# Output chunks turned, added and stored inside the last LSTM stage instead of behind it

## The edit

In iterations 1 to 3 of stage 5, the 8 chunks of the iteration before are turned. This happens in four places of an iteration (`TURN_AT`), between the input products and the hidden-state products of the units (step, stream) (1,1), (2,0), (2,1) and (3,0), two chunks at a time. They go into the f and o banks of the other stream, once ScalarE has read that stream's gates. VectorE adds the two chunks after the hidden state of the unit before, and the other stream's next input products for the gates f and o wait for these additions. Behind the stage only the last 8 chunks are left: four in stream 0's banks, added between the cell state and the hidden state of the last unit, and four in stream 1's banks. VectorE's loop over the 4 iterations of this stage is unrolled, TensorE's has its first iteration written out. The stores and ScalarE's program stay as they are.

```diff
+TURN_AT = {(1, 1): 0, (2, 0): 2, (2, 1): 4, (3, 0): 6}
+TURNS = 8
...
+            def turn_back(c, j):
+                for b in range(CB):
+                    at = c * CB + b
+                    dst = bank[j][:, b * N:(b + 1) * N]
+                    mm(dst, H16[:, bass.ds(at * (2 * N), N)], ident16[:, 0:N], stop=False)
+                    last = mm(dst, H16[:, bass.ds(at * (2 * N) + N, N)], ident16[:, N:2 * N], start=False)
+                last.then_inc(h_turned, 1)
...
-                with pe.Fori(0, L['iters']) as it:
+                def lstm_products(it, prev=None):
...
+                                lent = (s, 0) if a == 1 else (s - 1, 1)
+                                if prev is not None and lent in TURN_AT and gi in (F_, O_):
+                                    pe.wait_ge(result_ready, prev * TURNS + (TURN_AT[lent] + gi - 1))
...
+                            if prev is not None and (s, a) in TURN_AT:
+                                drained = unit_offsets(1 - a, s if a == 1 else s - 1)[1] + GATES
+                                pe.wait_ge(gate_ready, it * L['gates'] + (L['gates0'] + GATES_AHEAD + drained))
+                                for n in range(2):
+                                    turn_back(prev * TURNS + (TURN_AT[s, a] + n), 4 * (1 - a) + 2 + n)
...
-            def turn_back(c, j, read):
-                if read is not None:
-                    pe.wait_ge(result_ready, read)
-                for b in range(CB):
-                    at = c * (2 * CB) + (j * CB + b)
-                    dst = bank[j][:, b * N:(b + 1) * N]
-                    mm(dst, H16[:, bass.ds(at * (2 * N), N)], ident16[:, 0:N], stop=False)
-                    last = mm(dst, H16[:, bass.ds(at * (2 * N) + N, N)], ident16[:, N:2 * N], start=False)
-                last.then_inc(h_turned, 1)
-            pe.wait_ge(h_ready, UNITS - PLAN[5]['units'] + H_AHEAD)
-            pe.wait_ge(gate_ready, PLAN[5]['gates0'] + PLAN[5]['iters'] * PLAN[5]['gates'] + GATES_AHEAD)
-            for j in range(2):
-                turn_back(0, j, None)
-            with pe.Fori(1, NB // CB // 2) as c:
-                for j in range(2):
-                    turn_back(c, j, c * 2 + (j - 1))
+                if z < 5:
+                    with pe.Fori(0, L['iters']) as it:
+                        lstm_products(it)
+                else:
+                    lstm_products(0)
+                    with pe.Fori(0, L['iters'] - 1) as prev:
+                        lstm_products(prev + 1, prev)
+            gates_end = PLAN[5]['gates0'] + PLAN[5]['iters'] * PLAN[5]['gates'] + GATES_AHEAD
+            for a in range(2):
+                pe.wait_ge(gate_ready, gates_end - (1 - a) * GATES)
+                pe.wait_ge(h_ready, UNITS - (1 - a) + H_AHEAD)
+                for j in range(4):
+                    turn_back(NB // CB - TURNS + (4 * a + j), 4 * a + j)
...
+                def add_turned(c, j):
+                    chunk_ = X[:, bass.ds(c * CW, CW)]
+                    dve.wait_ge(h_turned, c + 1)
+                    D.tensor_tensor(chunk_, chunk_, bank[j][:, :], ALU.add).then_inc(result_ready, 1)
+                def add_pair(prev, s_, a):
+                    for n in range(2):
+                        add_turned(prev * TURNS + (TURN_AT[s_, a] + n), 4 * (1 - a) + 2 + n)
+                def last_steps(it, prev):
+                    for s_ in range(p):
+                        for a in range(2):
+                            cell_state(it, a, s_)
+                            if prev is not None and s_ == p - 1 and a == 1 and prev == L['iters'] - 2:
+                                for j in range(4):
+                                    add_turned(NB // CB - TURNS + j, j)
+                            hidden_state(it, a, s_)
+                            produced = (s_, 1) if a == 0 else (s_ + 1, 0)
+                            if prev is not None and produced in TURN_AT:
+                                add_pair(prev, *produced)
...
+                else:
+                    for it in range(L['iters']):
+                        last_steps(it, it - 1 if it > 0 else None)
+            for j in range(4, 8):
+                add_turned(NB // CB - TURNS + j, j)
 _INS = ['x', 'adj', 'L0_gnn_W1', 'L0_gnn_b1', 'L0_gnn_W2', 'L0_gnn_b2', 'L1_gnn_Wg0', 'L1_gnn_bg0', 'L1_gnn_Wg1',
```

More of the change, by code:

```diff
@@ L1337, in _ @@
                 L, p = PLAN[z], PERIOD[z]
[L1338 to L1373, removed]
-                    else:
@@ new lines, in cell_state @@
+                def cell_state(it, a, s_):
+                    u, g, pr = unit_offsets(a, s_)
+                    gates0 = L['gates0'] + GATES_AHEAD + g
+                    i_, g_, f_, o_ = (unit(t, z) for t in gate_slot[a])
+                    c_ = unit(c_slot[a], z)
+                    dve.wait_ge(gate_ready, it * L['gates'] + (gates0 + 2))
+                    if s_ == 0:
+                        D.tensor_tensor(c_, i_, g_, ALU.mult).then_inc(c_ready, 1)
+                        return
+                    D.tensor_tensor(i_, i_, g_, ALU.mult).then_inc(cell_prod, 1)
+                    dve.wait_ge(gate_ready, it * L['gates'] + (gates0 + 3))
+                    D.tensor_tensor(f_, f_, c_, ALU.mult).then_inc(cell_prod, 1)
+                    dve.wait_ge(cell_prod, it * (2 * L['prods']) + 2 * (L['prods0'] + pr + 1))
+                    D.tensor_tensor(c_, i_, f_, ALU.add).then_inc(c_ready, 1)
@@ new lines, in hidden_state @@
+                def hidden_state(it, a, s_):
+                    u, _, _ = unit_offsets(a, s_)
+                    dve.wait_ge(tanh_ready, it * L['units'] + (L['units0'] + u + 1))
+                    o_, tanh_ = unit(gate_slot[a][O_], z), unit(tanh_slot(a, p), z)
+                    if s_ < p - 1:
+                        hi, lo = (unit(h_slot[a][:, k * CW:(k + 1) * CW], z) for k in range(2))
+                    else:
+                        hi, lo = (windows(z, it, a, p - 1, k) for k in range(2))
+                    product = unit(gate_slot[a][F_], z)
+                    stt(product, o_, LO_SCALE, tanh_, ALU.mult, ALU.mult).then_inc(product_ready, 1)
+                    dve.wait_ge(product_ready, it * L['units'] + (L['units0'] + u + 1 + H_AHEAD))
+                    D.tensor_scalar(hi, product, 1.0 / LO_SCALE, None, ALU.mult).then_inc(hi_ready, 1)
+                    dve.wait_ge(hi_ready, it * L['units'] + (L['units0'] + u + 1))
+                    stt(lo, hi, -LO_SCALE, product, ALU.mult, ALU.add).then_inc(h_ready, 1)
@@ L1375, in _ @@
+                if p == 1:
+                    with dve.Fori(0, L['iters']) as it:
+                        cell_state(it, 0, 0)
+                        cell_state(it, 1, 0)
+                        hidden_state(it, 0, 0)
+                        hidden_state(it, 1, 0)
+                elif z < 5:
+                    with dve.Fori(0, L['iters']) as it:
                         for s_ in range(p):
                             for a in range(2):
-                                cell_state(a, s_)
```

## What the kernel has to compute

```python
h = relu(layernorm(x))
h = relu(adj @ (h @ Wg0 + bg0))
h = relu(adj @ (h @ Wg1 + bg1))
for p in 1..4:                          # windows of p nodes
    wins = h[:, :nw*p].reshape(B*nw, p, H)
    last = lstm_last(Wih[p-1], Whh[p-1], bih[p-1], bhh[p-1], wins)   # gates i, f, g, o; p steps
    h[:, (i+1)*p - 1] = last            # written back, the next p reads it
return x + h
```

## Baseline

| what | value |
|---|---|
| median of 3 runs (lowest to highest) | 1373.78 us (1373.56 to 1374.36) |
| profiled execution: its time, its span | 1375.05 us, 1373.3 us |
| TensorE matmul busy | 1134.8 us, 83% of the span |
| VectorE busy | 1088.1 us, 79% |
| ScalarE busy | 811.5 us, 59% |
| written to HBM | 8.39 MB |
| first turned chunk added / end of the span | 1329.57 us / 1373.3 us |

### One profiled run, no edit

One profiled execution on the slowest core, in us unless ns is written; L12 is line 12 of the kernel. 1 busy time (PEld: TensorE's weight loads), 2 busy tenths in 40 slices (PEclk: granted clock), 3 DMA queues, 4 the chain that ended last, 5 costly groups with the idle time before them and its releaser, 6 DMA issues.

```text
span 1373.3 us, 21711 instructions
## 1 busy us (share of the span) xinstructions
PE 1134.8 (83%) x5298; PEld 753.7 (55%) x5298; DVE 1088.1 (79%) x4252; ACT 811.5 (59%) x2043; POOL 170.5 (12%) x477
## 2 busy tenths in 40 slices
PE   5888888877653666359999999989999998999987
PEld 4666676666542555357878874433333444444445
DVE  6888888888999999748875558877777777677774
ACT  2344444444632666102257778877789998998840
POOL 4333333333450000012200000000000000000000
PEclk9999999999999667559999999999999999999985
DMA  8200000000000000000000000000000000000016
GB/s 242 75 1 1 1 1 1 1 1 1 1 1 0 0 0 0 0 1 0 0 1 0 0 0 0 0 0 0 0 0 0 0 0 0 1 0 0 0 47 198
DMA packets 23036, 19.90 MB, mean 14 GB/s; under 512 B 788, under 2 KB 17848, under 8 KB 22968
## 3 DMA queue, kind: packets, MB, share of 16 engines
q1 hardware_dynamic: 22968, 19.22, 5.0%
HBM read 10.83 MB, written 8.39 MB: 14 GB/s over the span
## 4 chain that ended last, share of the span: by engine, by line
PE 39%; DVE 39%; ACT 13%; issue 7%; DVEq 1%; ACTq 0%; DMA 0%; POOL 0%; POOLq 0%
PE bank L664 39%; DVE work L921 14%; ACT work L628 7%; DVE step_cols L921 3%; DVE step_cols L1028 2%; ACT work L636 2%; DVE work L1095 2%; ACT work L492 2%; DVE work L1097 2%; DVE work L1020 1%; DVE work L1346 1%; DVE H L1365 1%; DVE work L1352 1%; DVE work L1350 1%; DVE work L1023 1%
## 5 line engine op out<-in xcount | busy, mean ns | idle before, releaser
L664 PE MATMUL bank<-work 128*128 128x1 f32 (+46 forms) x1050 | 294.1, 412 | 76.3 <-DVE work L921 52.7
L664 PEld LDWEIGHTS bank<-work 128*128 128x128 f32 x1050 | 244.1, 321 | 128.3 <-DVE work L921 114.3
L921 DVE SCALAR_TENSOR_TENSOR work<-work 128x12 f32<-128x12 f32 (+5 forms) x718 | 241.7, 366 | 80.0 <-ACT work L636 75.9
L628 ACT ACTIVATE work<-bank,bias_cols,sign_tmp 128x512 f32<-128x512 f32 (+2 forms) x364 | 248.1, 757 | 16.2 <-PE bank L664 15.8
L664 PE MATMUL bank<-work,split_weights 128*128 128x512 f16 (+2 forms) x768 | 173.2, 373 | 6.5 <-DVE work L1365 5.2
L664 PEld LDWEIGHTS bank<-work,split_weights 128*128 128x128 f16 x768 | 72.9, 99 | 98.5 <-DVE work L1365 11.8
L492 ACT COPY work<-bank 128x128 f32<-128x128 f32 (+63 forms) x127 | 27.2, 214 | 156.2 <-PE bank L664 156.2
L636 ACT ACTIVATE work<-work 128x512 f32<-128x512 f32 (+2 forms) x132 | 81.1, 619 | 55.6 <-DVE work L1352 29.0
L921 DVE SCALAR_TENSOR_TENSOR work<-work,step_cols 128x1 int32<-128x1 int32 x252 | 56.2, 223 | 51.5 <-ACT step_cols L495 46.9
L664 PE MATMUL bank<-H,split_weights 128*128 x336 | 79.7, 387 | 8.9 <-ACT work L628 6.8
L664 PE MATMUL bank<-pack_tile,split_weights 128*128 128x512 f16 x360 | 82.5, 379 | 5.2 <-ACT work L628 5.2
(11 more groups left out here) (316 smaller groups left out, 2224.1 us busy)
## 6 DMA issues: line engine op xcount, KB each, us to landing
out_dram<-X SPq DMA_DIRECT2D x32, 256.0 KB, 2.3
w<-in_L_gnn_W_dram SPq DMA_DIRECT2D x2, 64.0 KB
wg<-in_L_gnn_Wg_dram SPq DMA_DIRECT2D x2, 64.0 KB
X<-in_x_dram SPq DMA_DIRECT2D x8, 0.5 KB, 10.9
adj_s<-in_adj_dram SPq DMA_DIRECT2D x1, 64.0 KB, 2.0
bias_rows<-in_L_gnn_b_dram SPq DMA_DIRECT2D x2, 0.5 KB
bias_rows<-in_L_gnn_bg_dram SPq DMA_DIRECT2D x2, 0.5 KB
bias_rows<-in_L_gnn_bih_dram SPq DMA_DIRECT2D x1, 8.0 KB
```

The costliest lines, as they stand in the source:

```text
L628: A_.activation(unit(gate_slot[a][gi], z), unit(bank[4 * a + gi], z), GATE_FUNC[gi], bias=bias_cols[:, c:c + 1], scale=1.0 if p == 1 else ...
L664: return T.matmul(dst, lhsT, rhs, start=kw.get("start", True), stop=kw.get("stop", True))
L921: return D.scalar_tensor_tensor(dst, in0, scalar, in1, op0, op1)
```

## Timing with the edit

The kernel now needs 1.7% less time.

The changed kernel takes 1350.21 us (median of 4 runs, 1350.13 to 1352.05) against 1373.89 us, a ratio of 0.983 with a 95% interval of 0.9819 to 0.9842: 23.7 us less.

A forecast was written before the change was run, and what follows sets the result against it. TensorE was taken to bound stage 5, and turning at the half clock the tail behind it. 12.6 + 2.1 + 8.4 - 43.5 = -20.4 us gave 1353.4 us; with new waits 1354 us was expected, range 1350 to 1363 us.

The forecast's parts named there:

- The price inside the stage: Stage 5, TensorE without room: twelve pairs of chunks at 1.05 us each at the full clock add 12.6 us.
- VectorE has 10 idle us in 44, the additions should fit: Stage 5: twelve additions of 1.4 us fit VectorE's idle time, as a unit gets longer by the pair.
- At the half clock it is the turning that sets the pace: Old 43.5 us tail, clock 0.50: TensorE, busy 32.9 of 38 us, sets the pace, not the stores at 69%.
- The tail of 8.4 us behind the last hidden state: Kernel's end: four turns 4.8 us, an addition 0.7, then 2.9 to the end; 8.4 us instead of 43.5.
- The milder rival: Stage 5: computed addresses hold small matmuls to 2.6 us a pair, 18 us more, about 1372 us; no separate chance given.
- The strongest rival: Stage 5: pairs break TensorE's dense sequence, clock drops to 0.50, costing 62 us, some 1415 us; slower 0.03.
- The last hidden state 2.1 us later: Stage 5's end: four additions of 0.69 us take 2.8 us where the tanh took 0.6, delaying it about 2.1 us.

## Afterwards

### Why the prediction was right, and where its steps missed

The forecast was 1354 us, in a range of 1350 to 1363; measured were 1350.21 us, inside the range by 0.2 us. The main cause is the one named: work that stood alone behind the LSTM now runs beside it. From the last hidden state to the end of the kernel 43.5 us became 7.6, and the price was 12.05 us in the last stage and 1.1 us in its last unit. Going by the medians, 23.7 us were won. The stores are a needed part of the overlap: with turning and additions left inside the stage but all 32 stores held until the last addition, the kernel took 1379.2 us, more than the 1373.9 of the kernel before. With nothing moved and only the last loop of turns written out, so that its addresses are constants, it took 1363.2 us, its stores then busy at 0.92 to 0.99 until the end. So some 13 of the 23.7 us came only with overlapping.

**The price inside the stage, forecast as 12.6 us for twelve pairs of chunks at 1.05 us each on a TensorE without slack: right in its mechanism, and near in size (12.05 us) partly by luck.** TensorE does set the pace, for with additions of 8 columns instead of 512 the time stayed at 1350.2 us. But no pair cost 1.05 us. That was the busy time of 16 matmuls, the end of the last one taken in; inside a dense sequence nine pairs took 0.89 us and three about 1.8 us, some 13.5 us together. Against that stood 1.5 us that no step had foreseen: with neither turns nor full additions in the stage it took 139.76 us against 141.22 before. Those 1.5 us lie at the beginnings of the iterations, where TensorE waits a little less; VectorE's unrolled loop fits this, but no run shows that it is the cause. These misses nearly cancel.

**"VectorE has 10 idle us in 44, the additions should fit": they fit, by 0.36 us a unit.** That idle time was no free room, since 8.0 of the 10.4 us were the wait for a tanh that VectorE's own result starts, inside a serial chain. With the additions in it the chain is 5.71 us long, against 6.07 us of TensorE. With the turns taken away and the additions kept the kernel took 1346.7 us, only 3.5 us less (5.4 less inside the stage, 2.0 more behind it, where VectorE was late); with both away it took 1337.0. The busy share did not show this second limit; the wait for tanh in each unit would have, at 0.7 us, inside a chain of 4.4 us to which 1.29 us of additions come.

**"At the half clock it is the turning that sets the pace" of the old tail: the turning, but not the clock alone.** At the same granted clock of 0.50 a small matmul took 135 ns, start to start, in the loop with computed addresses (1.08 us for 8) and 106 ns with constant ones (0.85 us for 8), and the loop also left TensorE a gap of 0.32 us at every turn. So something besides the clock held the loop. The Trainium skill, in "TensorE: Matmul & The Clock Gate", section "Back-to-back issue gap", gives N/1.2 ns at the lower clock as the gap between matmuls, weight loads left out, which is 107 ns for 128 columns; the 106 ns agree with that, and the 135 ns do not.

**The tail of 8.4 us behind the last hidden state: 7.6 us were measured, from two errors of opposite sign.** For the four last turns 4.8 us were forecast from the loop's pace, though four chunks at the 1.3 us named would be 5.2; with constant addresses they took 3.4. The last store was put at 2.9 us after the last addition and took 3.35.

**The milder rival, computed addresses that hold back the small matmuls inside the stage, was priced at 18 us if all pairs were hit.** Three of twelve were, the first of each iteration. With the loop written out they fell from 1.82 to 0.89 us and the time by 2.1 us, to 1348.15 us. What sets these three apart is not shown. It would fit that the first pair's instructions come late behind a wait for gates read only just before: ScalarE had finished reading the other stream's gates 0.5 us ahead of the first pair (1222.55 against 1223.06 us) and 1.5 us ahead of the second (1228.57 against 1230.07).

**The strongest rival, a fall of the clock inside the stage, did not occur:** the granted clock read 1.00 there, with TensorE busy for 42.2 of 44 us. In one variant it did: with the turns taken away and the additions kept, TensorE stood idle for 2.56 us between two iterations, and the clock read 0.76 from 1256 to 1262 us, soon after it had begun again at 1254.5.

**The last hidden state 2.1 us later, because four additions stand ahead of it: 1.1 us were measured.** The four additions took 2.47 us together and not 4 x 0.69, as they overlap at their ends, and they started 0.12 us ahead of the last tanh; besides, VectorE's last cell state came 0.3 us earlier after the last products, and its last hidden state took 0.25 us less. Together: 12.05 + 1.1 + 7.6 - 43.5 = -22.8 us, where -20.4 were forecast. The remaining 0.9 us of the medians' 23.7 lie ahead of the stage, as far as the profiled executions show, and are not explained by any run here; other executions of code that is the same there reached the stage between 1177.8 and 1178.7 us, the changed kernel at 1178.0, the kernel before, in an execution 1.2 us over its median, at 1179.9.

### What to carry to other kernels

When an epilogue holds three resources one after the other, bound the end by each: moving the matmuls out of it gained nothing here while all stores stayed. An engine's idle time is room only if it isn't waiting for an answer to its own result; add up the serial chain of a period, with the new work in it, and compare it with the pace-setting engine's period. In a loop of small matmuls look at the time of one at the granted clock before blaming the clock: writing the loop out made this tail 10.6 us shorter, with nothing moved.

### What the runs showed of the hardware

Small matmuls of 128 columns on 16-bit data took 56 ns each at a granted clock of 1.00 (16 in 0.89 us), with constant addresses in all twelve pairs of the stage and with computed ones in nine of the twelve; the other three pairs, the first of an iteration with computed addresses, took 114 ns a matmul at the same 1.00. At 0.50 it was 106 ns with constant addresses and 135 ns in the loop that computes them. So twice the clock was worth 50 ns a matmul where nothing held the issue back, and computed addresses cost nothing in one place and 58 ns in another.

In the kernel before, and in the same kernel with only its last loop written out, TensorE stood idle for over 4 us (4.42 and 4.31) ahead of the loop's turns and began again at a granted clock of 0.50. The clock came back where the loop was written out: 64 small matmuls ran in one piece from 1329.1 us on, the clock read 0.50 up to 1335 us and 1.00 from 1337 to 1352 us. In the loop with a gap of 0.32 us at each turn it stayed at 0.50, with TensorE busy for 32.9 of 38 us. The Trainium skill says in "TensorE: Matmul & The Clock Gate", section "What's actually happening", that "the default state is throttled, and activity releases the throttle". The written-out tail agrees with that; the tail in the loop, busy for 32.9 of 38 us and still at 0.50, does not bear it out.

32 stores of 256 KB, in rows of 512 bytes, left at 284 GB/s from 1350 to 1374 us in the kernel whose stores were all held until the last addition, with the 16 DMA engines busy all the time:

```profile
1350.00:1374.00 24.00, 0.00 (x0) 0.00 (x0) 0.00 (x0) 0.00 (x0) 0.00 (x0) 0.50 1.02 284
```

Stores beside the LSTM cost it nothing that could be measured: the stage took 153.27 us with them and 153.22 us without.
